# Post-norm attention and gated MLP on eight cores: the first normalised tiles, the start of the gate steps and the router's products are re-ordered

## The edit

The turned tiles go to the second banks, `pg[1]` and `pu[1]`. The first step of gate and up waits for tiles 0 to 3 only; the last two tiles are turned after its gate half and after its up half. ScalarE writes the normalised f32 tiles behind the first four SiLUs, two a step, and no longer between the turned tiles. The router's products begin at step 3, go to a bf16 buffer in SBUF rather than to the banks of the down products, and each waits for the one before; the routed weight is made after step 33, and the first down products no longer wait for it.

```diff
+        jk = sb("jk", [128, 1024], BF16)
+        pt2 = [pg[1], pu[1]]
...
+        ROUTED = (16, 1)
-            k = left if (gi, tt) == (15, 1) else min(left, 5 - tt) if gi >= 2 else 0
+            k = min(left, 5 if 8 <= n < 20 else 4) if n >= 3 else 0
...  # TensorE
-                        mm = ten.transpose(pg[p][:].bitcast(BF16)[:, c * 128:c * 128 + 128],
+                        mm = ten.transpose(pt2[p][:].bitcast(BF16)[:, c * 128:c * 128 + 128],
...
-            turn(NT - 2)
-            turn(NT - 1)
...
-                if n < 4:
-                    ten.wait_ge(t_xt, 2 * NT)
+                if n < 2:
+                    ten.wait_ge(t_xt, NT if n == 0 else 2 * NT)
...
+                    if n == 0:
+                        turn(NT - 2 + half)
...  # down products
-                    else:
-                        ten.wait_ge(t_cmb, 1)
...  # ScalarE
             for i in range(NT):
-                if i >= 3:
-                    turned(i - 3)
                 sca.wait_ge(t_st, i + 1)
                 sca.activation(sdv[:, i:i + 1], sdv[:, i:i + 1],
                                AF.Sqrt).then_inc(t_sd, 1)
-                sca.wait_ge(t_stg, i + 1)
-                sca.activation(xtile(i), xtile(i), AF.Identity, bias=nmr[:, i:i + 1],
-                               scale=rst[:, i:i + 1]).then_inc(t_x1, 1)
-            for i in range(NT - 3, NT):
+                if i >= 2:
+                    turned(i - 2)
+            for i in range(NT - 2, NT):
                 turned(i)
...  # behind each SiLU
-                if (gi, tt) == (15, 1):
+                for i in range(2 * n, 2 * n + 2) if n < NT // 2 else ():
+                    sca.wait_ge(t_rt, i + 1)
+                    sca.wait_ge(t_stg, i + 1)
+                    sca.activation(xtile(i), xtile(i), AF.Identity, bias=nmr[:, i:i + 1],
+                                   scale=rst[:, i:i + 1]).then_inc(t_x1, 1)
+                if (gi, tt) == ROUTED:
...  # VectorE, router product
-                if n >= 2:
-                    vec.wait_ge(t_lg, n - 1)
-                o = (n % 2) * 1024
+                if n:
+                    vec.wait_ge(t_lg, n)
                 vec.scalar_tensor_tensor(
-                    pd4[:, o:o + 1024], xtile(i, half * 1024, half * 1024 + 1024), 1.0,
+                    jk[:], xtile(i, half * 1024, half * 1024 + 1024), 1.0,
...
-                if (gi, tt) == (15, 1):
+                if (gi, tt) == ROUTED:
                     weights_of_routed()
```

More of the change, by code:

```diff
@@ L925, in build_nc @@
         N_LG = 128
+        ROUTED = (16, 1)
         logits_after = []
         left = N_LG
-        for gi, tt in steps:
-            k = left if (gi, tt) == (15, 1) else min(left, 5 - tt) if gi >= 2 else 0
+        for n in range(len(steps)):
+            k = min(left, 5 if 8 <= n < 20 else 4) if n >= 3 else 0
             logits_after.append(k)
@@ L1076, in turned @@
                         x1T3[:, 8 * p:8 * p + 8, i * 128:(i + 1) * 128],
-                        pg[p][:].bitcast(BF16).rearrange("p (c t) -> p c t", c=8),
+                        pt2[p][:].bitcast(BF16).rearrange("p (c t) -> p c t", c=8),
                         AF.Copy).then_inc(t_xt, 1)
             for i in range(NT):
-                if i >= 3:
-                    turned(i - 3)
                 sca.wait_ge(t_st, i + 1)
```

## What the kernel has to compute

```python
x = layernorm(x + attention(x))            # 2 x 4096 tokens, width 2048
# then the feed-forward part, h = x after the first norm:
logits = h @ router.T                      # 8 experts
w = softmax(top_k(logits, 2)).sum(-1)      # weight of the one routed MLP
y = mlp(h, shared: 8192 inner) + w * mlp(h, routed: 1024 inner)
out = layernorm(h + y)                     # mlp = down(silu(gate(h)) * up(h))
```

## Baseline

| what | before |
|---|---|
| time, median of 3 runs | 2955.81 us |
| profiled execution's own time | 2956.07 us |
| its span on the slowest core | 2955.0 us |
| TensorE busy, share of the span | 93% |
| VectorE, ScalarE busy | 46%, 27% |
| granted TensorE clock, 1378 to 1400 us, then 1409 to 1426.4 us | 0.77, 0.71 |
| granted clock 1426.4 to 1640 us | 1.00 |
| busy TensorE in 1409 to 1426.4 us (17.4 us) | 8.00 us |
| first group of down products, and each later one in the chain | 56.98 us, 55.25 us |
| products of SiLU and up (VectorE), each | 0.69 us |

### Profiler output for the unedited kernel

One profiled execution on the slowest core, in us unless ns is written; L12 is line 12 of the kernel. 1 busy time (PEld: TensorE's weight loads), 2 busy tenths in 40 slices (PEclk: granted clock), 3 DMA queues, 4 the chain that ended last, 5 costly groups with the idle time before them and its releaser, 6 DMA issues.

```text
span 2955.0 us, 49116 instructions; the slowest of 8 cores (2944.9 to 2955.0 us)
## 1 busy us (share of the span) xinstructions
PE 2751.1 (93%) x18296; PEld 1494.5 (51%) x18296; DVE 1352.1 (46%) x2545; ACT 797.7 (27%) x1558; POOL 110.4 (4%) x211
## 2 busy tenths in 40 slices
PE   4999889989999999888899899999999999999997
PEld 3764346666666666544444344444444444444442
DVE  3342427777777777744388531121213121221216
ACT  2333006666666666512200000000000000000002
POOL 1100000000000000000000000000000000000000
PEclk9999999999999999999999999999999999999999
DMA  8654447000100000043455344434444444444412
GB/s 139 119 86 75 90 93 128 11 19 11 20 11 14 16 11 16 2 143 57 93 115 121 72 72 79 78 72 81 77 72 84 74 73 84 72 74 84 72 29 114
DMA packets 50083, 203.24 MB, mean 69 GB/s; under 512 B 5888, under 2 KB 18176, under 8 KB 33408
## 3 DMA queue, kind: packets, MB, share of 16 engines
q0 software_dynamic: 34752, 161.53, 31.5%
q1 hardware_dynamic: 15104, 38.57, 3.9%
HBM read 346.90 MB, written 14.68 MB: 122 GB/s over the span
## 4 chain that ended last, share of the span: by engine, by line
PE 76%; DVE 12%; issue 6%; ACT 4%; DMA 1%; DVEq 0%; SPq 0%; ACTq 0%; POOLq 0%
PE pg L1041 17%; PE pu L1041 17%; PE pd L1059 15%; PE pkvA L310 4%; DVE nmx L823 4%; PE pd L1020 3%; PE pBC L658 3%; PE pkvA L339 3%; PE pkvA L377 3%; PE pSC L687 2%; PE pSC L689 2%; PE pTC L720 2%; PE pOC L733 2%; ACT P L787 2%; DVE Pt L849 1%
## 5 line engine op out<-in xcount | busy, mean ns | idle before, releaser
L1041 PE MATMUL pg<-x1T,W 128*128 128x512 bf16 x2304 | 520.8, 379 | 1.5 <-ACT x1T L1075 1.5
L1041 PE MATMUL pu<-x1T,W 128*128 128x512 bf16 x2304 | 520.8, 379 | 0.0
L1059 PE MATMUL pd<-W,OH 128*128 128x512 bf16 x2304 | 502.1, 380 | 18.2 <-DVE cmb L1173 12.8
L1199 DVE TENSOR_TENSOR OH<-gs,pu 128x512 bf16<-128x512 bf16 x144 | 99.1, 688 | 761.6 <-PE pu L1041 761.6
L1095 ACT ACTIVATE gs<-pg 128x512 bf16<-128x512 f32 x144 | 86.0, 597 | 1280.3 <-PE pg L1041 1280.2
L823 DVE TENSOR_REDUCE nmx<-pSC 128x1 f32<-128x1024 f32 x320 | 355.9, 1112 | 52.4 <-PE pSC L689 29.0
L787 ACT ACTIVATE P<-pSC,nmx 128x1024 bf16<-128x1024 f32 x320 | 328.4, 1026 | 166.9 <-DVE nmx L823 166.6
L1059 PEld LDWEIGHTS pd<-W,OH 128*128 128x128 bf16 x2304 | 224.3, 98 | 294.6 <-issue 28.6
L1041 PEld LDWEIGHTS pg<-x1T,W 128*128 128x128 bf16 x2304 | 225.4, 98 | 273.2 <-issue 1.6
L1041 PEld LDWEIGHTS pu<-x1T,W 128*128 128x128 bf16 x2304 | 225.4, 98 | 271.9
L1181 DVE TENSOR_TENSOR xs<-xs,pd 128x512 f32<-128x512 f32 x256 | 176.0, 688 | 267.7 <-PE pd L1059 267.7
(11 more groups left out here) (165 smaller groups left out, 2053.8 us busy)
## 6 DMA issues: line engine op xcount, KB each, us to landing
W<-wgu POOLq DMA_DIRECT2D x72, 1024.0 KB, 8.3
W<-wdn POOLq DMA_DIRECT2D x36, 1024.0 KB, 8.3
W<-xz POOLq DMA_DIRECT2D x24, 512.0 KB, 6.6
W<-wo POOLq DMA_DIRECT2D x4, 2048.0 KB, 38.1
xs<-xr SPq DMA_DIRECT2D x8, 1024.0 KB, 14.4
stg<-rw SPq DMA_DIRECT2D x16, 512.0 KB, 4.9
out<-xs SPq DMA_DIRECT2D x8, 1024.0 KB, 3.9
W<-wqd POOLq DMA_DIRECT2D x12, 512.0 KB, 5.8
```

Source lines behind the costliest of these rows:

```text
L1041: mm = ten.matmul(bank[:], gu(gi)[:, o:o + 128], x1T[:, dc * TOK + tt * 512:dc * TOK + tt * 512 + 512], start=(dc == 0), stop=(dc == NDC - 1))
L1059: mm = ten.matmul(pd(n), OH[:, o:o + 128], wd(u)[:, ic * 512:ic * 512 + 512], start=(ic == 0), stop=(ic == 7))
```

## Measured

The edit saved 1.2% of the run time.

| what | before | after |
|---|---|---|
| time, median | 2955.75 us | 2920.25 us |
| ratio after to before, 95% interval | | 0.9881 [0.9862, 0.9901] |
| profiled execution's own time | 2956.07 us | 2918.81 us |
| its span on the slowest core | 2955.0 us | 2917.8 us |
| start of the projection | 1278.31 us | 1280.08 us |

"Before" is here the runs made beside the changed kernel. The change saves 35.5 us, 1.2%. Some executions, of the kernel before and of three of the experiments, had one or both dies at a lower clock and took longer: the medians of the experiments leave the slow ones out, and as such executions still widen two of the intervals, the profiled execution's own time is given beside the ratio.

What follows compares the result with a forecast made beforehand. TensorE was taken to bound the time before and after; 23 us from the first seam and 11 us from the second sum to 34 us, giving 2922 us, range 2914 to 2934 us.

Steps and rivals of the forecast that it cites:

- where the normalised tiles are turned, for 23 us: First seam, projection to second gate step: stall-free work ends 25 us earlier, less about 2 us for one added wait.
- ahead of the first down products, for 11 us: Second seam: 12.8 us weight wait and 1.7 us of slow first down group go; some lag allowed; 11 us taken.
- sixteen half turns: First seam: turning tiles on TensorE, sixteen at 0.61 us, counted as 9.8 us of stall-free work.
- the f32 writes being taken out of the seam: First seam: with ScalarE's f32 writes no longer between the copies, the copies fit under the projection blocks.
- its work without stalls: First seam: seven more blocks, 24.6 us, and half turns, 9.8 us, end near 1401 us instead of 1426.33 us.
- one wait ahead of the second step: First seam: the change adds about 2 us ahead of the second gate step, for the last tile's copies.
- The wait of 12.8 us: Second seam: TensorE's wait for the routed weight, 12.8 us, goes.
- each router product, made one behind the other: Second seam, VectorE: 1.4 us each behind a full wait, against 1.19 us before; 29 steps give just enough, 200 us.
- The 3.5 us taken off for lag: Second seam: late router products may delay the first down products by some microseconds, so only 11 us is taken.
- the way to no gain: Router products at 1.7 us need 238 us instead of 200; TensorE waits 38 us, time 2960 us; no separate chance.

## Afterwards

### Why the prediction was right

**The seams and the sum.** It was said that TensorE bounds the time and that the change acts at two places, the seams, where TensorE stood still: where the normalised tiles are turned, for 23 us, and ahead of the first down products, for 11 us, 2922 us in all. The traces show 22.4 us, and 12.8 + 1.5 = 14.3 us; the time is 2920.25 us. That the first number came out so near is in part luck, as two errors met. Each of the sixteen half turns (eight transposes) was priced at 0.61 us, the length of one in the timeline; one followed the other after 0.45 us, so the turns were put 2.6 us too high. Against it, waits of 2.7 + 0.3 us for the first tile's copies were left in the changed kernel, and the turn and the block of matmuls behind them took 1.6 us longer at a lower clock; both were put at nothing.

**The main cause.** The larger gain is the first, and it came from the order of ScalarE's work. Before the change ScalarE stood in line behind its own f32 writes of the normalised rows. In the old order the copies of a turned tile came behind the write of a tile two further on, which waited for VectorE's bf16 tile. TensorE waited 19.0 us for banks in that stretch; with the change 3.0 us. Putting ScalarE's old order back into the changed kernel, and nothing else, lost 17.4 of the 22.4 us (15.7 us in the median time), and its profile showed a wait of 6.9 us for the first tile's copies and 13.6 + 0.9 = 14.5 us in all.

**The reason given was only half of it.** The prediction put the gain on the f32 writes being taken out of the seam. With all eight writes kept there, but each placed behind the copies of the tile two earlier, the kernel took 2919.25 us, the changed kernel's time. The writes' 8 x 2.1 us weren't too much for ScalarE; in the old order it idled 19.0 us waiting for VectorE's bf16 tiles, and in the other 6.2 us. Each ScalarE instruction stood behind the one before it even when only that one had to wait. The Trainium skill, in Perfetto Trace Analysis, section Tensor Engine Instruction (MATMUL, LD_WEIGHTS), says that ScalarE, VectorE and GpSimd are strict FIFOs; for ScalarE the timelines of both orders agree: with the old order the first tile's copies begin at 1382.98 us, as the write ahead of them ends, though the tile had been turned by 1374 us. It was the order that had to change; that the writes went behind the SiLUs changed nothing that can be measured.

**The first step on four tiles.** The prediction didn't price it alone; it counted its work without stalls and added 2 us for one wait ahead of the second step, which measured 1.7 us. Making the first step wait for all eight tiles again cost 5.2 us in the median time and 6.2 us from the first turn to the second step, as the copies of the last two tiles then stood open. The second banks for the turned tiles belong to this part, since the first step fills the first ones; no run tests them alone.

**The routed weight.** The wait of 12.8 us went, as said. With the weight made ahead of the first down products again, TensorE waited 10.8 us for it and the kernel was about 10.6 us slower, so making the weight later, with no wait for it, gives most of this gain. The other 2.0 us come from the router products: the last of them ended about 6 us behind step 31's matmuls, where it had been 8 us. The products' new buffer in SBUF is what lets the down products start first; before, the router products were written to the down products' own banks. No run shows what the later weight would give without it.

**The router products.** The prediction put each router product, made one behind the other, at 1.4 us; from one start to the next it measured 1.33 us. The product took 1225 ns, to SBUF in bf16, where it had taken 1265 ns, to the banks in f32. The 3.5 us taken off for lag didn't come: when the products ended, three groups of down products stood finished and a fourth was being made, TensorE had four banks, and it didn't wait. This is the term that made the forecast 2 us too high. VectorE wasn't behind as a whole, as it idled 1.06 us ahead of the SiLU product of step 31; what came late were the four router products behind that one. There was little to spare: the first of the down sums began at 1631.36 us and takes 0.69 us, and the fifth group of down products, the first to need a bank again, was due at 1625.26 + 4 x 1.73 = 1632.2 us. By this estimate, slower products, which were named as the way to no gain, would have held TensorE almost at once; no run made them slower.

### What to carry to other kernels

When an engine that has time to spare holds up the busiest one, look at what stands ahead of the late instruction in its own queue, and at what that one waits for, before taking work away from the engine: here the same ScalarE work in another order was worth as much as less work. A side result that is needed only at the end (here a weight for the last group) should be made behind the hand-over that it delays, with as many banks as the late engine needs to catch up. To price such a change, count the work of the stretch without its stalls, and subtract. Take the time from one instruction's start to the next's, not the length of each, and add what stays slow behind the stalls that are left.

### What the runs showed of the hardware

In this kernel a wait cost TensorE more than its own length. In the changed kernel the only long wait in the seam is 2.67 us, for tile 0's copies, and the work behind it is slow (timeline of TensorE after; [idle before <- what ended it]):

```profile
1380.28 0.65 PE L1012 MATMUL pg<-ident,stg 128*128 128x128 bf16 x8 [2.67 <-ACT x1T L1075]
1381.19 1.01 PE L1012 MATMUL pu<-ident,stg 128*128 128x128 bf16 x8 [0.27 <-ACT x1T L1075]
1381.99 4.67 PE L1023 MATMUL pd<-W,OH 128*128 128x512 bf16 x16
1386.51 0.61 PE L1012 MATMUL pg<-ident,stg 128*128 128x128 bf16 x8
```

Eight transposes take 1.01 us instead of 0.61, sixteen matmuls 4.67 us instead of 3.62 elsewhere in the seam. The granted clock was 0.50, the lower of its two levels (1.2 and 2.4 GHz), from 1381 to 1384 us, and 1.00 from 1385 us; ahead of it TensorE had stood still for the 2.67 us and made eight transposes. Over 1378 to 1400 us the mean is 0.92 after the change and was 0.77 before. With the down products waiting 10.81 us for the routed weight again, the first 20 of them lost about 2 us, at a mean granted clock of 0.68 from 1633.8 to 1640 us.

ScalarE changed between square root, copy and f32 write tile by tile in the seam, and its timeline with the writes behind the copies shows one table load there, 1.28 us at 1367.53 us, and the next only ahead of the first SiLU. In the changed kernel the f32 writes alternate with the first four SiLUs, behind one table load at 1411.03 us. The Trainium skill, in ScalarE: Activation LUTs, section Table sets: the hidden batching unit, says that cheap functions such as copy and identity are in every table set; these traces agree as far as they go, with the f32 write (identity) in two sets and the copy in one.
